# A block of linear attention and a routed layer: x in paired transfers, gate columns, first routing and last tiles in another order

## The diff under test

In the loads of x, two transfers of two tiles replace four of one, VectorE waits once per pair, and the inverse deviations are computed for tiles 0 to 2 and then 3. `gate_cols(0)` goes behind `sig_q(12)`, `gate_transpose(0)` behind the query of unit 12, and `gate_row(0)` to unit 13. In step 3 the first hw is split ahead of ScalarE's work on the next layer norm and of VectorE's statistics. For tile 6, ScalarE copies the product out and GpSimd multiplies it by the gate, in place of VectorE; the low-rank product of tile 6 goes ahead of the last feed-forward product, which is cut into three chunks and one.

```diff
@@ loads, SyncE
-            for t in range(TPB):
-                sp.dma_start(x_sb[:, t, :], x_d[t]).then_inc(x_in[t], 16)
+            for t in (0, 2):
+                sp.dma_start(x_sb[:, t:t + 2, :], x_d[t:t + 2].rearrange("t p n -> p t n")).then_inc(x_in[t], 16)
...
+                elif t == TILES - 2:
+                    sp.wait_ge(gated_out, 1)
...
-                sp.wait_ge(out_ready, 2 * (TPB - 1) + half + 1)
+                sp.wait_ge(out_ready, 2 * (TPB - 2) + half + 1)
@@ GpSimd
-            rstd(0, 0, 0, 2)
-            rstd(1, 0, 2, TPB)
+            rstd(0, 0, 0, 3)
+            rstd(1, 0, 3, TPB)
...
+            pool.wait_ge(raw_out, 2)
+            pool.wait_ge(hw_ready, TILES)
+            pool.tensor_tensor(x_sb[:, TILES - 2, :], et[:, 1, :], gates[:, 1, 1, :], ALU.mult).then_inc(gated_out, 1)
@@ ScalarE
+            def ffn_copy(t):
+
+                act.wait_ge(l_done, t + 1)
+                act.wait_ge(res_ready, TPB)
+                for half, cols in enumerate((slice(0, FH), slice(FH, HID))):
+                    act.activation(et[:, 1, cols], ffn_bank(t)[half][:, 0:cols.stop - cols.start],
+                                   ACT.Copy).then_inc(raw_out, 1)
...
-                if u == 12:
+                if u == 13:
                     gate_row(0)
                 exp_q(u)
...
+                if s == 3:
+                    hw_hi(0)
                 if s >= 1:
                     ln2_tile(s - 1)
...
-                if s >= 3:
+                if s >= 4:
                     hw_hi(s - 3)
...
             hw_hi(TILES - 3)
+            hw_hi(TILES - 2)
             route_exp(TILES - 1)
-            hw_hi(TILES - 2)
+            ffn_copy(TILES - 2)
             hw_hi(TILES - 1)
@@ VectorE
-                dve.wait_ge(rstd_ready, min(t // 2 + 1, 3))
+                dve.wait_ge(rstd_ready, 1 if t < 3 else 2 if t == 3 else 3)
...
-                dve.wait_ge(x_in[t], 16)
+                if t % 2 == 0:
+                    dve.wait_ge(x_in[t], 16)
                 stats(t, 0, t)
...
-                if u == 11:
-                    gate_cols(0)
...
                 sig_q(u)
+                if u == 12:
+                    gate_cols(0)
...
                 attn_out(s)
+                if s == 3:
+                    hw_lo(0)
                 stats(TILES + s, 1, s)
...
-                if s >= 3:
+                if s >= 4:
                     hw_lo(s - 3)
...
             route_max(TILES - 1)
+            hw_lo(TILES - 2)
             route_weights(TILES - 1)
-            hw_lo(TILES - 2)
-            ffn_out(TILES - 3)
+            ffn_out(TILES - 3, (0,))
             hw_lo(TILES - 1)
-            ffn_out(TILES - 2)
+            ffn_out(TILES - 3, (1,))
             ffn_out(TILES - 1)
@@ TensorE
             ln1_transpose(1)
+            ln1_transpose(2)
             piece_transpose(0)
-            ln1_transpose(2)
             ln1_transpose(3)
...
                     query(u, 1)
-                if u == 11:
+                if u == 12:
                     gate_transpose(0)
...
             ffn(TILES - 1, 1)
+            hw_transpose(TILES - 2)
             lora(TILES - 3)
-            hw_transpose(TILES - 2)
-            ffn(TILES - 1, 0)
+            lora(TILES - 2)
+            ffn(TILES - 1, 0, range(KC - 1))
             hw_transpose(TILES - 1)
-            lora(TILES - 2)
+            ffn(TILES - 1, 0, range(KC - 1, KC))
             lora(TILES - 1)
```

More of the change, by code:

```diff
@@ L244, in build @@
         tail_in, pre_mul, pre_ready = sem("tail_in"), sem("pre_mul"), sem("pre_ready")
+        raw_out, gated_out = sem("raw_out"), sem("gated_out")
         block = ctx.enter_context(nc.Block())
@@ L410, in shift1 @@
             def shift1(t):
-                pool.wait_ge(rstd_ready, min(t // 2 + 1, 3))
+                pool.wait_ge(rstd_ready, 3)
                 pool.tensor_scalar(rs[:, 0, 2, t:t + 1], mv[:, 0, t, 0:1], -1.0, rs[:, 0, 1, t:t + 1], ALU.mult,
                                    ALU.mult).then_inc(shift1_ready, 1)
-            rstd(0, 0, 0, 2)
-            rstd(1, 0, 2, TPB)
+            rstd(0, 0, 0, 3)
+            rstd(1, 0, 3, TPB)
             def part(i, h):
@@ L1061, in hw_lo, with ffn_out @@
                 dve.tensor_tensor(hwT[:, t % 2, 1, :], ps_mod[:, 0:P], hwT[:, t % 2, 0, :].bitcast(F32), ALU.subtract).then_inc(hwl_ready, 1)
-            def ffn_out(t):
+            def ffn_out(t, halves=(0, 1)):
                 b = t // TPB
@@ L1073, in ffn_out @@
                     dve.wait_ge(pre_mul, t - TPB + 1)
-                for half, cols in enumerate((slice(0, FH), slice(FH, HID))):
+                for half in halves:
+                    cols = (slice(0, FH), slice(FH, HID))[half]
                     n = cols.stop - cols.start
@@ L1294, in project, with ffn @@
                     ins.then_inc(o_done, 1)
-            def ffn(t, half):
+            def ffn(t, half, ks=range(KC)):
                 if half == 1:
@@ L1305, in ffn @@
                 pe.wait_ge(bias_set, 2 * t + 2 - half)
-                for k in range(KC):
+                for k in ks:
                     pe.matmul(dst, h2[:, t % 2, 0, k, :], fhi[:, k, cols], start=False, stop=False, skip_group_check=True)
@@ L1310, in ffn @@
                                     skip_group_check=True)
-                ins.then_inc(fr_done if half else f_done, 1)
+                if ks[-1] == KC - 1:
+                    ins.then_inc(fr_done if half else f_done, 1)
             def hw_transpose(t):
```

## The program it belongs to

```python
mod = (silu(c) @ wmod).reshape(2, 6, 1, 512)          # sa, ca, ga, sb, cb, gb
ga, gb = (2 * (g >= 0) - 1) * maximum(abs(g), 0.25)    # the two gates
h = layernorm(x) * (1 + ca) + sa
q = elu(h @ Wq.T + bq) + 1                             # 8 heads of 128 used
r = (q @ M) / (q @ z + 1e-6)                           # per head
x = x + ga * (repeat(r) @ Wo.T)
h = layernorm(x) * (1 + cb) + sb
base = h @ base_W.T + base_b
p = softmax(h @ router_W.T + router_b)                 # 15 logits, top 8 kept
w = top 8 of p, summed over the experts they map to
x = x + gb * (base + ((h @ A.T) * w) @ B * 2)
```

## Baseline

| | before |
|---|---|
| device time, median of 3 | 170.41 us (170.34 to 170.65) |
| the profiled execution | 169.77 us, span 167.9 us |
| TensorE busy | 158.8 us, 95% |
| VectorE, ScalarE, GpSimd busy | 115.8, 89.3, 111.7 us |
| TensorE waits, by the waits view | 1.4 us for the first piece of wmod, 0.7 for the gate columns, 0.5 for hw's low part, 0.4 for WQ's low part, 0.3 for a normalized q |
| granted TensorE clock | full in every slice |

### One profiled run, no edit

The page is one execution under the profiler, slowest core; times in us unless marked ns, Lnnn a source line. Parts: engine busy times, 40 slices in busy tenths (PEclk is TensorE's granted clock), DMA queues, the critical chain, the costliest instruction groups (busy, mean ns, idle before and its releaser), DMA issues.

```text
span 167.9 us, 2538 instructions
## 1 busy us (share of the span) xinstructions
PE 158.8 (95%) x848; PEld 126.7 (75%) x848; DVE 115.8 (69%) x270; ACT 89.3 (53%) x190; POOL 111.7 (67%) x135
## 2 busy tenths in 40 slices
PE   6789999999999799999999999989999999999992
PEld 2355588878487486688488898978988989899982
DVE  3756587594839973977066796986776567767763
ACT  3214676898968675965204963352543516337520
POOL 2677889969952999999993298969253382538000
PEclk9999999999999999999999999999999999999999
DMA  5899999999999999463002950000101010000105
GB/s 171 275 377 407 417 424 407 297 215 207 211 213 205 304 241 366 155 213 127 4 4 66 422 203 6 0 0 2 66 15 49 0 62 4 29 34 0 62 4 187
DMA packets 7812, 27.08 MB, mean 161 GB/s; under 512 B 1628, under 2 KB 1904, under 8 KB 5880
## 3 DMA queue, kind: packets, MB, share of 16 engines
q1 hardware_dynamic: 6648, 20.63, 32.6%
q0 software_dynamic: 864, 6.29, 18.3%
q10 hardware_dynamic: 288, 0.01, 0.1%
HBM read 24.78 MB, written 2.14 MB: 160 GB/s over the span
## 4 chain that ended last, share of the span: by engine, by line
PE 65%; DVE 17%; DMA 8%; ACT 2%; issue 2%; POOL 2%; SPq 1%; DVEq 0%; ACTq 0%
PE bank L1218 22%; PE bank L1291 17%; DMA ring<-wq_dram 4%; DVE sig L939 4%; PE bank L1309 4%; PE bank L1307 4%; PE bank L1308 4%; PE bank L1270 3%; PE bank L1328 3%; DMA ring<-rscr 3%; PE bank L1232 2%; PE bank L1197 1%; DVE stat L815 1%; DVE x_sb L1031 1%; DVE bank L1029 1%
## 5 line engine op out<-in xcount | busy, mean ns | idle before, releaser
L1218 PE MATMUL bank<-HT,WQ 128*128 128x512 f32 x192 | 48.0, 398 | 0.9 <-POOL WQ L427 0.4
L1218 PEld LDWEIGHTS bank<-HT,WQ 128*128 128x128 f32 x192 | 35.0, 188 | 11.8 <-issue 3.7
L606 ACT ACTIVATE bank<-bank,mods 128x128 f32<-128x128 f32 (+1 forms) x39 | 17.0, 484 | 18.4 <-PE bank L1197 18.0
L1291 PE MATMUL bank<-MW_hi,ql 128*128 128x512 f32 x64 | 25.0, 391 | 0.0
L1307 PE MATMUL bank<-WQ,HT 128*128 128x328 f32 x64 | 21.2, 331 | 0.0
L1309 PE MATMUL bank<-WQ,HT 128*128 128x328 f32 x64 | 20.0, 313 | 0.0
L909 DVE SCALAR_TENSOR_TENSOR sig<-bank,bqs,et 128x512 f32<-128x512 f32 x16 | 11.9, 747 | 11.4 <-ACT et L651 11.2
L649 ACT ACTIVATE et<-bank,bqs 128x512 f32<-128x512 f32 x16 | 10.9, 684 | 8.4 <-PE bank L1218 8.1
L400 POOL TENSOR_SCALAR rs<-mv 128x1 f32<-128x1 f32 (+2 forms) x11 | 2.3, 210 | 19.3 <-DVE mv L817 19.1
L1308 PE MATMUL bank<-HT 128*128 128x328 f32 x48 | 15.0, 312 | 0.0
L624 ACT ACTIVATE hn<-x_sb,rs 128x512 f32<-128x512 f32 x8 | 6.5, 814 | 15.2 <-POOL rs L407 15.2
(11 more groups left out here) (173 smaller groups left out, 374.2 us busy)
## 6 DMA issues: line engine op xcount, KB each, us to landing
wosum<-wo_dram POOLq DMA_DIRECT2D x6, 1024.0 KB, 10.0
ring<-wmod_dram SPq DMA_DIRECT2D x4, 1024.0 KB, 11.4
x_sb<-x_dram SPq DMA_DIRECT2D x8, 256.0 KB, 7.4
ring<-wmod_dram SPq DMA_DIRECT2D x4, 512.0 KB, 8.6
wosum<-wo_dram SPq DMA_DIRECT2D x2, 1024.0 KB, 11.6
ring<-rscr SPq DMA_DIRECT2D x2, 1024.0 KB, 5.6
out_dram<-x_sb SPq DMA_DIRECT2D x7, 256.0 KB, 2.0
ring<-fw_dram SPq DMA_DIRECT2D x2, 655.0 KB, 8.4
```

Of the source, the lines that this page charges most:

```text
L606: return act.activation(dst, src, ACT.Identity, bias=shift, scale=scale)
L1218: ins = pe.matmul(q_bank(u)[:, :], WQ[:, w, h, k, :], HT[:, b, half, k, :], start=(half == 0 and k == 0 and w == 0), stop=(half == 1 and k ...
L1291: ins = pe.matmul(o_bank(t)[:, :], lhs, MW[w][:, h, :], start=(h == 0 and a == 0 and w == 0), stop=(h == HEADS - 1 and a == 1))
```

## A guess before measuring

After about 21 us TensorE was taken to bound the kernel, so the change acts through its waits: gate transpose +2.0, start −0.3, first routing −0.5, tail 0.0, sum +1.2 us, giving 171.6 us, range 170.7 to 172.6.

## On the chip

Change in run time: +2.5%.

| | before | after |
|---|---|---|
| device time, median | 170.38 us (169.36 to 170.65) | 174.62 us (173.74 to 174.90) |
| ratio, 95% interval | | 1.0251 (1.0196 to 1.0307) |
| the profiled execution | 169.77 us, span 167.9 us | 174.90 us, span 173.1 us |
| TensorE waits for the gate columns | 0.7 us | 4.3 us |
| granted TensorE clock | full in every slice | 0.6 and 0.5 in two slices |

The whole interval lies above 1, so the kernel is slower; that it is slower by more than 2% is not certain, as the lower end is 1.0196. The profiled execution of the changed kernel is its slowest, so the two profiled executions lie 5.1 us apart and the medians 4.2.

What follows compares the result with a forecast made beforehand.

Steps and rivals of the forecast that it cites:

- the chain: Behind query 12: relu 0.69 us, exponential 0.63, sigma 0.75, columns about 1.2, then the gate transpose; TensorE has nothing to fill it.
- the cost of the gate transpose: Transpose directly behind query 12 on TensorE: wait of about 3.0 to 3.4 us, query 12 about 1.3 earlier; net about +2.0.
- the wait: TensorE, executing in order, stands for about 3.0 to 3.4 us behind query 12, before the gate transpose.
- The small terms: Everything but the gate transpose: start −0.3 us past unit 12, first routing −0.5, tail 0.0.
- The start: Loads: four issues become two, what follows is issued 0.9 us earlier; bandwidth limits it to −0.5, 0.3 getting past unit 12.
- The first routing: ScalarE and VectorE take the first hw ahead of other work; the wait of 0.50 us goes: −0.5.
- The tail: One multiplication leaves VectorE, but the last exponential waits for a 0.28 us copy: 0.0, within 0.3 either way.

## Review

### Why the direction was right and the size wrong

The kernel became slower, as forecast, by 4.2 us and not by the 1.2 of the forecast; 174.62 us lies above its range of 170.7 to 172.6.

**The main cause.** The gate transpose was put directly behind the query of unit 12 on TensorE, and the columns that it turns behind the sigma of unit 12 on VectorE, which needs that query. TensorE's list goes in order, so it stood idle for 4.3 us, and the query behind the idle time then ran at half clock, 5.2 us instead of 2.9. With these placements alone undone the kernel took 168.39 us (0.9928 of the time before); with them alone made it took 175.83 us (1.0356); with the whole change kept and only the transpose moved one query on it took 168.97 us (0.9950).

**Right: the chain.** The forecast named the sequence query, relu, exponential, sigma, columns, transpose, with nothing to fill it. That is what the trace of the changed kernel shows between 58.3 and 62.65 us. It also had query 12 begin 1.3 us earlier because VectorE no longer does the columns first: it began at 55.43 us, and with the gate part alone undone at 56.77, 1.34 later.

**The step that failed: the cost of the gate transpose.** The forecast put it at about +2.0 us net. It was 6.0: the first product of M and Wo, behind query 13, began at 68.73 us in the changed kernel and at 62.71 with the gate part alone undone, and the ratio of the gate part alone, 1.0356, is about 6.0 us too. Of the 4.0 us that the forecast lacked, 1.1 is a longer wait (4.3 against 3.2, the middle of the forecast) and 2.8, by the traces, is a low clock that it did not have at all. What is left is 0.1.

**Wrong in size: the wait.** It was put at 3.0 to 3.4 us and was 4.3. Two terms were known and not added. ScalarE's relu began 0.27 us after the end of query 12, held by two splits of Wo ahead of it, whose transfer landed at 57.52 us. That the splits held it is seen in five traces with the late columns: the landing moved between 56.97 and 58.35 us, and the relu began 1.06 us behind it in each. The three column operations took 2.0 us from 60.61 to 62.59 and not 1.2.

**Missing: the clock.** The forecast had no term for what an idle TensorE costs afterwards. In the trace of the kernel before the granted clock is full everywhere, so no row priced it; but that kernel also has no wait over 1.7 us on TensorE, so its full clock was evidence only for such waits. Behind 4.3 us of idleness the clock granted was 0.5, which is 1.2 GHz. With four products without use laid into the wait, 3.6 us long, the transpose ran at the same moment, the clock stayed full behind it (1.00), and the kernel took 171.86 us, 2.8 less than the change. By the traces the next matrix product after the query began 2.77 us sooner; measured by the ratios to the kernel before (1.0153 and 1.0251) the gain is 1.7 us, so that the loss exists is shown, and its size is less sure. The Trainium skill, TensorE: Matmul & The Clock Gate, Part 1, says that TensorE's clock is gated by how busy the engine has been lately, and that this gate has two levels, 1.2 and 2.4 GHz. The trace of the changed kernel agrees: each one-microsecond window from 62 to 68 us has 0.50, each from 69 us on 1.00. A forecast of a long wait in a kernel that is bound by TensorE needed the rival "and then half clock": 1.2 + 2.8 + 1.1 for the longer wait is 5.1, the distance of the two profiled executions; the medians lie 4.2 apart.

**The small terms: right in sum, not all shown one by one.** Together, with the gate part undone, they measured -1.2 us by the ratio (-0.7 to -1.7); the forecast had -0.8 for them. The start was put at -0.5 us with 0.3 passing unit 12. The first query product began at 12.38 us and not at 12.97, but that gain isn't shown to come from the paired loads: in a kernel with the old loads, which had only the gate part changed, it began at 12.26, and with the new loads and the gate part undone at 12.57. The transfer that ScalarE waits for ahead of unit 12 landed at 57.52 us in the changed kernel, at 57.86 in the kernel before and also at 57.86 with the new loads and the gate part undone. The first routing was put at -0.5: from the projection of tile 3 to that of tile 4 it took 10.40 us, against 11.16 in the kernel before and 10.89 with the gate part alone, so it gained 0.5 to 0.8. The next such stretch was 0.22 longer (10.63 against 10.41), which no kernel with only one of the two parts shows; its cause is open. The tail was put at 0.0 and became about 0.1 us longer.

### What to carry to other kernels

Before moving work in an in-order list, write down what its input needs: if the input is made from the result of the instruction just ahead, the engine will stand for the whole round trip, and one independent block between them shortens the wait; one query brought it from 4.3 to 1.4 us here, and the kernel from 174.62 to 168.97. In this kernel a long idle stretch of TensorE had a second price, which the profile of a kernel without such stretches can't show: look at the granted clock in the windows behind the wait, and measure the price by laying useless products into it. Size such a filler from rows with the same operands.

### What the runs showed of the hardware that was not expected

- The low clock's price differs between executions of nearly the same hole: behind 4.7 us of idleness the query took 3.8 us with the gate part alone, behind 4.3 us it took 5.2 in the full change. The times of the gate part alone spread from 174.38 to 176.84 us, those with four useless products in the hole only from 171.78 to 172.09. The execution of 174.38 us had a mean granted clock of 0.989 over its span; the other three, 175.41 to 176.84 us, had 0.98.
- A product of two float32 operands over 512 columns, the moving one a single column repeated, took 0.87 us at full clock (16 in 13.95 us), each shown as two records; one of fp32r operands 0.24 (12 in 2.88 us). No run tells the type from the repeated column.
- VectorE's operations on 8 columns took 0.16 us at their shortest and up to 1.2 beside GpSimd's work. In the changed kernel the one begun at 60.83 ended at 62.02, GpSimd's two subtractions at 61.99; the next began at 62.05 and ended at 62.59, GpSimd's copy at 62.58. In the kernel before the long one ended at 55.41 and GpSimd's operation at 55.39. The Trainium skill, SBUF — State Buffer, "SBUF: two separate sides", has VectorE and GpSimd share one pair of ports under an exclusive lock, held for a whole instruction, if VectorE's operation uses two ports or has two inputs in SBUF, as these have. The ends 0.01 to 0.03 us apart agree with it. No run here took GpSimd's work away, so the cause of the slow columns is read and not shown.
